# Last edge pass: counted tiles in fours that share 39 columns, rounds of three gathered and three counted chunks, keys made in the filter pass

### Which function is being tuned?

```python
def _L3_gnn_ref(x, edge_index, W1, b1, W2, b2):
    src = edge_index[0]
    dst = edge_index[1]
    agg = jax.ops.segment_sum(x[src], dst, num_segments=x.shape[0])
    h = (1.0 + EPS) * x + agg
    h = jnp.maximum(h @ W1 + b1, 0.0)
    return h @ W2 + b2
...
h = jnp.maximum(_layernorm(x, axis=-1), 0.0)
x = x + _L3_gnn_ref(h, edge_index, ...)
```

### What was edited?

Rounds have six chunks, three gathered and three counted: 16 rounds and two chunks left over. Four counted tiles share 39 columns of the counts, which begin at the first tile's first destination; the tiles begin at columns 0, 5, 12 and 18 of the share and are 39, 18, 18 and 21 columns wide. The blocks are the 49 that hold nodes, cut into four banks; for each bank four matmuls accumulate the share's four tiles, and ACT copies one bank (up to 507 columns) in one step. The product by counts is 147 matmuls of 234 columns for 24 tiles, and its result is added in six windows of 39 columns. One DVE instruction makes the low one-hots of four tiles. The keys, and a test that they fit (otherwise the wide path is taken), are made by `plan_counts` on DVE at the start of the filter pass, from two arrays loaded there. The load of the table no longer waits for numbers kept in its place.

```diff
-ROUND, GATHERED = 5, 3
+ROUND, GATHERED = 6, 3
+SHARE = 4
+SHARE_COLS = 39
+SHARE_FIRST, SHARE_WIDTH = (0, 5, 12, 18), (SHARE_COLS, 18, 18, 21)
...
+def plan_counts(v, k, m, planned, tile_first, tile_last, plan, fit):
+    T = rounds_of(k)[0] * ROUND * C
+    assert T * P <= k.E
+    ch = Chain(v, planned)
+    of_share = lambda t: t[:, 0:T].rearrange("p (g i) -> p g i", i=SHARE)
+    first, last = plan[0][:], plan[1][:]
+    ch.add(v.tensor_copy(first, tile_first[:]))
+    ch.step(v.tensor_copy(last, tile_last[:]))
+    begins = of_share(first)[:, :, 0:1].to_broadcast([P, T // SHARE, SHARE])
+    ch.step(v.tensor_tensor(of_share(last), of_share(last), begins, ALU.subtract))
+    at = tile_first[:].bitcast(F32)
+    ch.step(v.tensor_tensor(of_share(at), of_share(first), begins, ALU.subtract))
+    for i in range(SHARE):
+        part = of_share(last)[:, :, i]
+        ch.add(v.tensor_scalar(part, part, float(1 - SHARE_FIRST[i] - SHARE_WIDTH[i]), None, ALU.add))
+        part = of_share(at)[:, :, i]
+        ch.add(v.tensor_scalar(part, part, -float(SHARE_FIRST[i]), None, ALU.add))
+    ch.wait()
+    ch.add(v.tensor_reduce(fit[:, 0:1], last[:, 0:T], AX.X, ALU.max))
+    ch.step(v.tensor_reduce(fit[:, 1:2], at[:, 0:T], AX.X, ALU.min))
+    ch.add(v.tensor_scalar(fit[:, 0:1], fit[:, 0:1], 0.0, None, ALU.is_le))
+    ch.step(v.tensor_scalar(fit[:, 1:2], fit[:, 1:2], 0.0, None, ALU.is_ge))
+    ch.add(v.tensor_copy(fit[0:1, 3:4], m.narrow_i[:]))
+    ch.step(v.tensor_tensor(fit[:, 2:3], fit[:, 0:1], fit[:, 1:2], ALU.mult))
+    ch.step(v.tensor_tensor(fit[0:1, 2:3], fit[0:1, 2:3], fit[0:1, 3:4], ALU.mult))
+    ch.add(v.tensor_copy(m.fits_i[:], fit[0:1, 2:3]))
+    whole_no, valid = tile_last[:], plan[1][:]
+    ch.step(v.tensor_scalar(whole_no, m.src_idx[:], P - 1, None, ALU.bitwise_and))
+    ch.step(v.tensor_copy(m.low[:], whole_no))
+    ch.step(v.tensor_scalar(whole_no, m.src_idx[:], 7, None, ALU.logical_shift_right))
+    ch.step(v.tensor_copy(m.key[:], whole_no))
+    for i in range(SHARE):
+        part = of_share(m.key[:])[:, :, i]
+        ch.add(v.scalar_tensor_tensor(part, part, float(SHARE_WIDTH[i]), of_share(at)[:, :, i], ALU.mult, ALU.add))
+    ch.step(v.tensor_scalar(valid, m.place_f[:], float(W_NARROW), None, ALU.is_lt))
+    ch.step(v.tensor_tensor(m.key[:, 0:T], m.key[:, 0:T], m.place_f[:, 0:T], ALU.add))
+    ch.step(v.scalar_tensor_tensor(m.key[:], m.key[:], 1.0, valid, ALU.add, ALU.mult))
+    ch.step(v.tensor_scalar(m.key[:], m.key[:], -1.0, None, ALU.add))
...
 def mixed_sum_edges(nc, k, m, name, table):
-    NB, NC = k.NB, k.NC
-    COLS = NB * W_NARROW
-    PART = COLS // 2
-    L = 2 * C
-    HOTS = 4
+    NB = -(-k.N // P)
     GATHER = GATHERED
+    L = (ROUND - GATHER) * C
+    SHARES = L // SHARE
+    SUMS = SHARES * SHARE_COLS
+    COLS = NB * max(SHARE_WIDTH)
+    HOTS = 2 * SHARE
+    banks = [NB * n // SHARE for n in range(SHARE + 1)]
     rounds, rest = rounds_of(k)
-    slab = [NB * n // 4 for n in range(5)]
+    CUT = 44
+    slab = [0, 15, 30, CUT, NB]
     shares = [NB * 3 * n // (L - 1) for n in range(L)]
+    assert max(banks[n + 1] - banks[n] for n in range(SHARE)) * SHARE_COLS <= 512 and CUT * 2 * P <= NB * SUMS
...
-        counts = [sb(f"counts{b}", [P, NB, L * W_NARROW], BF16) for b in range(2)]
+        counts = [sb(f"counts{b}", [P, NB, SUMS], BF16) for b in range(2)]
         nodes = sb("nodes", [P, 3, NB, P], BF16)
-        whole = counts[1][:].rearrange("p n w -> p (n w)").bitcast(F32).rearrange("p (n d) -> p n d", d=P)
-        low, key = sb("low", [P, k.T], F32), sb("key", [P, k.T], F32)
-        whole_no = counts[0][:].rearrange("p n w -> p (n w)").bitcast(I32)[:, 0:k.T]
-        valid = counts[0][:].rearrange("p n w -> p (n w)").bitcast(F32)[:, k.T:2 * k.T]
+        whole_head = counts[1][:].rearrange("p n w -> p (n w)")[:, 0:CUT * 2 * P].bitcast(F32).rearrange("p (n d) -> p n d", d=P)
+        whole_tail = sb("whole_tail", [P, NB - CUT, P], F32)
+        whole = lambda q: whole_head[:, slab[q]:slab[q + 1], :] if q < 3 else whole_tail[:]
         number = sb("number", [P, COLS], F16)
-        number_i = counts[1][:].rearrange("p n w -> p (n w)").bitcast(I32)[:, 0:COLS]
+        number_i = counts[0][:].rearrange("p n w -> p (n w)").bitcast(I32)[:, 0:COLS]
         number_b = sb("number_b", [P, P], BF16)
-        low_hot = [sb(f"low_hot{n}", [P, P], BF16) for n in range(HOTS)]
-        key_hot = [sb(f"key_hot{n}", [P, COLS], BF16) for n in range(HOTS)]
+        low_hot = [sb(f"low_hot{n}", [P, SHARE, P], BF16) for n in range(HOTS // SHARE)]
+        key_hot = [sb(f"key_hot{n}", [P, NB * SHARE_WIDTH[n % SHARE]], BF16) for n in range(HOTS)]
...
-        count_ps = [ps(f"count{n}", [P, 2, 512]) for n in range(2)]
+        count_ps = [ps(f"count{n}", [P, 512]) for n in range(SHARE)]
...
-                sp.wait_ge(number_ready, 2)
-                sp.dma_start(whole, table.rearrange("(n p) d -> p n d", p=P)).then_inc(whole_loaded, 16)
-                sp.wait_ge(whole_loaded, 16)
+                blocks = table.rearrange("(n p) d -> p n d", p=P)
+                sp.dma_start(whole_head, blocks[:, 0:CUT, :]).then_inc(whole_loaded, 16)
+                sp.dma_start(whole_tail[:], blocks[:, CUT:NB, :]).then_inc(whole_loaded, 16)
+                sp.wait_ge(whole_loaded, 32)
...
-                            steps_of = ((10, 12, 13), (16, 17, 18), (21, 23, 24))[j]
+                            steps_of = ((12, 14, 16), (20, 22, 24), (28, 30, 32))[j]
                             gather_behind(pool, slots[r], idx[at.b][:, j * C:(j + 1) * C], s.gathered[r], table, s.idx_seen,
-                                          [(counted, at.n * L + (t + 3 - 2 * L)) for t in steps_of])
+                                          [(counted, at.n * L + (t + 1 + SHARE - 2 * L)) for t in steps_of])
...
-                            act.wait_ge(counted, at.n * L + t + 3)
-                            act.activation(counts[at.b][:, :, t * W_NARROW:(t + 1) * W_NARROW].rearrange("p (h n) w -> p h n w", h=2),
-                                           count_ps[t % 2][:, :, 0:PART].rearrange("p h (n w) -> p h n w", w=W_NARROW),
-                                           ACT.Copy).then_inc(count_free, 1)
+                            share, bank = t // SHARE, t % SHARE
+                            blocks = slice(banks[bank], banks[bank + 1])
+                            act.wait_ge(counted, at.n * L + (t + 1 + SHARE))
+                            place = count_ps[bank][:, 0:(banks[bank + 1] - banks[bank]) * SHARE_COLS]
+                            act.activation(counts[at.b][:, blocks, share * SHARE_COLS:(share + 1) * SHARE_COLS],
+                                           place.rearrange("p (n w) -> p n w", w=SHARE_COLS), ACT.Copy).then_inc(count_free, 1)
...
-                    ch = Chain(v, keys, 1)
-                    ch.step(v.tensor_scalar(whole_no, m.src_idx[:], P - 1, None, ALU.bitwise_and))
-                    ch.step(v.tensor_copy(low[:], whole_no))
-                    ch.step(v.tensor_scalar(whole_no, m.src_idx[:], 7, None, ALU.logical_shift_right))
-                    ch.step(v.tensor_copy(key[:], whole_no))
-                    ch.step(v.scalar_tensor_tensor(key[:], key[:], float(W_NARROW), m.place_f[:], ALU.mult, ALU.add))
-                    ch.step(v.tensor_scalar(valid, m.place_f[:], float(W_NARROW), None, ALU.is_lt))
-                    ch.step(v.scalar_tensor_tensor(key[:], key[:], 1.0, valid, ALU.add, ALU.mult))
-                    ch.step(v.tensor_scalar(key[:], key[:], -1.0, None, ALU.add))
...
                     def hots(at, t):
                         tile = at.n * (ROUND * C) + GATHER * C + t
-                        v.wait_ge(counted, 1 if at.static and at.n * L + t < HOTS - 2 else at.n * L + t + 3 - HOTS)
+                        if t % SHARE == 0 and not (at.static and at.n == 0 and t == 0):
+                            v.wait_ge(counted, at.n * L + t)
                         q = t % HOTS
-                        v.tensor_scalar(low_hot[q][:], number_b[:], low[:, ds(tile, 1)], None, ALU.is_equal).then_inc(hot_ready, 1)
-                        v.tensor_scalar(key_hot[q][:], number[:], key[:, ds(tile, 1)], None, ALU.is_equal).then_inc(hot_ready, 1)
+                        if t % SHARE == 0:
+                            v.tensor_tensor(low_hot[q // SHARE][:], number_b[:].unsqueeze(1).to_broadcast([P, SHARE, P]),
+                                            m.low[:, ds(tile, SHARE)].unsqueeze(2).to_broadcast([P, SHARE, P]), ALU.is_equal).then_inc(hot_ready, 1)
+                        v.tensor_scalar(key_hot[q][:], number[:, 0:NB * SHARE_WIDTH[q % SHARE]], m.key[:, ds(tile, 1)], None,
+                                        ALU.is_equal).then_inc(hot_ready, 1)
...
                     def windows_of(n, b, half):
-                        chunk = n * ROUND + GATHER + half
                         v.wait_ge(products, n + 1)
```

(102 more changed lines are left out.)

8 lines of the change are left out of this document (4 added, 4 removed).

### What did one profiled run look like?

The page is one execution under the profiler, slowest core; times in us unless marked ns, Lnnn a source line. Parts: engine busy times, 40 slices in busy tenths (PEclk is TensorE's granted clock), DMA queues, the critical chain, the costliest instruction groups (busy, mean ns, idle before and its releaser), DMA issues. The chain is left out here.

```text
span 4206.8 us, 77142 instructions
## 1 busy us (share of the span) xinstructions
PE 3638.6 (86%) x20694; PEld 3000.7 (71%) x20695; DVE 2146.0 (51%) x6675; ACT 1406.1 (33%) x1987; POOL 2780.8 (66%) x2916
## 2 busy tenths in 40 slices
PE   3749999998579999999997868898888875999997
PEld 1539999998448888888887846565655553777776
DVE  4864444444555555555556744454544445444442
ACT  2310000000241111111114756666667654444442
POOL 4767777777347777777751047777777765777772
PEclk9755555555675555555557987778778776999998
DMA  4742222222463333232323153333333322111112
GB/s 146 241 125 54 54 54 54 54 54 54 118 235 80 80 78 80 78 80 77 80 60 99 45 150 101 106 109 104 106 104 109 108 76 68 52 52 51 51 51 53
DMA packets 259340, 371.46 MB, mean 88 GB/s; under 512 B 53950, under 2 KB 180469, under 8 KB 258933
## 3 DMA queue, kind: packets, MB, share of 16 engines
q0 software_dynamic: 90624, 185.78, 17.1%
q1 hardware_dynamic: 161001, 176.11, 13.8%
q10 hardware_dynamic: 7440, 6.55, 0.5%
HBM read 322.48 MB, written 45.75 MB: 88 GB/s over the span
## 5 line engine op out<-in xcount | busy, mean ns | idle before, releaser
L922 POOL DMA_INDIRECT m_rows<-table,e_idx x1048 | 1004.5, 959 | 329.6 <-issue 290.7
L922 POOL DMA_INDIRECT m_hT<-table,e_idx x560 | 529.9, 946 | 169.6 <-issue 146.6
L922 POOL DMA_INDIRECT e_rows<-table,e_idx x480 | 462.4, 963 | 144.7 <-issue 139.6
L1305 PE MATMUL e_agg<-e_weights,m_ones 128*128 128x32 f32 x1568 | 481.6, 401 | 0.0
L1305 PEld LDWEIGHTS e_agg<-e_weights,m_ones 128*128 128x128 f32 x1568 | 428.3, 333 | 0.0
L922 POOL DMA_INDIRECT m_more<-table,e_idx x336 | 318.4, 948 | 102.0 <-issue 85.6
L1631 PE MATMUL e_out<-e_counts,e_nodes 128*128 128x256 bf16 x2964 | 382.6, 279 | 0.0
L2195 PE MATMUL e_x<-e_key,e_rows_T 128*128 x1568 | 373.9, 420 | 2.5 <-DMA e_key<-key_dram 2.5
L1473 ACT ACTIVATE e_counts<-e_count 128x832 bf16<-128x832 f32 x304 | 262.4, 864 | 318.6 <-PE e_count L1624 318.6
L2195 PEld LDWEIGHTS e_x<-e_key,e_rows_T 128*128 128x128 f32 x1568 | 352.3, 330 | 9.7 <-issue 7.3
L1782 PE MATMUL e_z<-e_edge,e_w 128*128 128x512 f32 x392 | 256.4, 789 | 113.0 <-DVEq L1967 96.8
(11 more groups left out here) (349 smaller groups left out, 6936.6 us busy)
## 6 DMA issues: line engine op xcount, KB each, us to landing
e_edge<-edge_T SPq DMA_DIRECT2D x98, 512.0 KB
lu_place<-lo_dram SPq DMA_DIRECT2D x49, 512.0 KB, 4.5
e_key<-key_dram SPq DMA_DIRECT2D x98, 256.0 KB
m_rows<-table,e_idx POOLq DMA_INDIRECT x1088, 2.5
key_dram<-key_out SPq DMA_DIRECT2D x13, 1024.0 KB, 4.7
m_hT<-table,e_idx POOLq DMA_INDIRECT x608, 2.5
e_rows<-table,e_idx POOLq DMA_INDIRECT x528, 2.6
table<-m_rows SPq DMA_DIRECT2D x26, 256.0 KB, 2.3
```

The lines of the kernel that those rows point to most:

```text
L922: pool.indirect_dma_start(rows[:, t, :], None, table, bass.IndirectOffsetOnAxis(ap=idx[:, t:t + 1], axis=0)).then_inc(landed[t * len(lande ...
L1305: ins = pe.matmul(to[:, 1:3, cols], m.ones[:], both[:, t, :, :], start=False, stop=(t == C - 1))
```

### How fast was the old version?

| | |
|---|---|
| time, median of three runs | 4212.73 us |
| the profiled execution: its own time, span of its records | 4209.2 us, 4206.8 us |
| PE, POOL, DVE, ACT busy over the span | 86%, 66%, 51%, 33% |
| filter pass: first product, last product of an edge chunk | 2460.6 us, 3435 us |
| last edge pass: first record | 3491.9 us |
| DVE, eight instructions on keys, 128x784, one after the other | 3494.2 to 3499.8 us; 0.57 to 0.98 us each |
| ACT, first split of the table (it waited for the load) | 3510.1 us |
| ACT split, DVE subtraction of a quarter of the table | 1.6 us, 1.9 us, 12 of each |
| first and last matmul of the product by counts | 3550.6 us, 4126.7 us |
| ACT copy of the counts of a tile, 128x832 | 864 ns |
| DVE one-hots of a counted tile, 128x128 and 128x832 | 285 ns and 447 ns |
| in the filter pass, first read of a product by DVE | 2467.8 us |

### Faster or slower?

Change in run time: -1.3%.

The kernel after takes 4153.24 us (median of four runs, 4152.16 to 4159.47) where the kernel before takes 4212.43 us (four runs): the ratio is 0.9866, with a 95% interval of 0.9849 to 0.9883. That is 59 us less.

A forecast was written before the change was run, and what follows sets the result against it. GpSimd's gathers bound the last pass before, TensorE after: round 0 to 3551 us, fifteen rounds of 34.7 us to 4071, end near 4092 against 4138.2 + 3.6 before; gain 48 us, loads perhaps 3 us, so 4168 us, range 4145 to 4194.

The forecast's parts named there:

- The main cause: Last edge pass: the same 24 gathers serve a round with 24 counted tiles, so 16 rounds replace 19; gain 48 us.
- Which engine sets the round, before and after: Last edge pass: GpSimd before, about 30.7 us with TensorE at 30 us; TensorE after, at 34.7 us.
- The length of a round: Last edge pass after the change: 34.7 us, from builds, product, sums and waits for one-hots; fifteen rounds take 520 us.
- Builds: TensorE in a round after: 1176 columns where there were 832, about 0.5 us each, 12.0 us for 24.
- Sums: TensorE in a round: three sums of 2.0 us and some 0.4 us of issue each, staying near 7.2 us.
- the 0.4 us of "issue": TensorE in a round: some 0.4 us added to each of three sums of 2.0 us.
- the 0.7 us for late one-hots: TensorE in a round after the change: some waits for one-hots, 0.7 us of the 34.7 us.
- The start of the pass: Last edge pass: round 0 stays with the splits and subtractions and should end near 3551 us.
- The end of the pass: Last edge pass: after 4071 us the last product and two sums add 20 us, ending near 4092 us.
- The filter pass: Its start: an estimated 17 us of DVE for the plan, absorbed because GpSimd's issue sets the pace, eight slots ahead.
- The 3 us given for the two new loads: Filter pass start: the plan's two loads may cost 3 us.
- The strongest rival: Last edge pass: TensorE's granted clock falls from 0.97 towards 0.79, round about 42 us, time about 4275 us; slower overall 0.05.

### Why was the prediction right, and where its sizes were off?

The prediction said 4168 us, between 4145 and 4194 us; 4153 us was measured. The main cause is the one it named: a round gathers as before and carries a sixth chunk. Before the change the rounds of the last pass were set by GpSimd, which issues 24 gathers of 0.94 + 0.30 us and an index copy in each, 31.1 us for five chunks; after it a round has the same 24 gathers for six chunks and TensorE sets it, at 33.5 us. So 18 rounds of 31.07 us (559 us) became 15 of 33.49 us (502 us). The proofs: leaving a third of the product out of the kernel before changed nothing (ratio 1.0003), leaving one gather of eight out gave 45 us; and the new column layout with the old rounds of five lost the whole gain (ratio 1.003), although TensorE was then idle for 13 us in 100. The shared columns save nothing by themselves. They make room for 24 counted tiles in a product of 234 columns, where 16 took 256.

**Which engine sets the round, before and after.** GpSimd before and TensorE after: right both times. In the kernel after, leaving one gather of eight out moved nothing (33.51 us a round), and TensorE's rounds take 33.0 to 33.6 us from the second on. But the prediction had TensorE 4 us above GpSimd (34.7 and 30.7 us), and it is 0.7 us: GpSimd's own round grew to 32.8 us, and its gathers are seen waiting for the wider one-hots on VectorE (40 of the 47 that begin inside one end 0.80 to 0.85 us after its end). With a third of the product left out TensorE gained 2.4 us of a possible 5.0 us a round, most of it while the gathers still ran ahead. Had the rounds got much shorter, this overlooked term would have shown in the time.

**The length of a round.** Forecast 34.7 us, measured 33.5 us, which is worth 18 us over 15 rounds and is the largest term that was off. Builds (24 of 0.50 to 0.54 us, 12.2 us) and the product (15.05 us) were sized right. Sums were put at 7.2 us and are 3 x 1.97 = 5.9 us, with 0.1 us ahead of each: the 0.4 us of "issue" added to each were found in the rounds of the kernel before, in which TensorE waited for gathers, and went with the waiting. And the 0.7 us for late one-hots was not there: TensorE is busy 100.00 of 100 us.

**The start of the pass.** Round 0, in which the table is split into its three parts, was expected to end where it did before (3551 us). It ended later: the first matmul of the product comes 70.0 us into the pass and not 58.7 us, 11.3 us in the other direction. The timeline of DVE in the kernel after shows it:

```profile
3514.67 2.16 DVE L1561 TENSOR_TENSOR e_counts<-e_counts,e_nodes 128x1920 f32<-128x1920 f32 x1 [3.55 <-ACT e_nodes L1509]
3516.74 0.68 DVE L1569 TENSOR_TENSOR e_low_hot<-e_number_b,m_low 128x512 bf16<-128x512 bf16 x1
...
3527.53 2.16 DVE L1561 TENSOR_TENSOR e_counts<-e_counts,e_nodes 128x1920 f32<-128x1920 f32 x1 [3.55 <-ACT e_nodes L1509]
3529.61 0.68 DVE L1569 TENSOR_TENSOR e_low_hot<-e_number_b,m_low 128x512 bf16<-128x512 bf16 x1
...
3540.59 2.16 DVE L1561 TENSOR_TENSOR e_counts<-e_counts,e_nodes 128x1920 f32<-128x1920 f32 x1 [3.55 <-ACT e_nodes L1509]
```

In round 0 ACT splits the table between its copies of counts, and DVE subtracts what was split between its one-hots. A build now needs the one-hots of all four tiles of a share, and ACT's next copy needs that build: the two engines go in step, share by share, with 3.55 us of DVE idle each time. That this order is the cause is read from the waits; no kernel with another order was run. The eight more builds of a round lie in this stretch too, and make about half of it: with the new layout but rounds of five, 16 builds, the first matmul of the product came 64.0 us into the pass, so of the 11.3 us 5.3 are there without them and 6.0 come with them.

**The end of the pass.** Forecast as 20 us from the lone product to the last sum's end, measured 21.5 us. From the start of the lone product to the next phase 11.4 us were gained: the leftover chunks are two and not three, their gathers are in time (the last sum waited 4.97 us for rows before, and waits for none now), and the product is 2 us shorter.

**The filter pass.** That it absorbs the new key work of VectorE at its start (17 us estimated, 15.2 us in the trace) was right: with 12 us more of DVE work at its start the kernel took 4157 us, ratio 0.9868 against 0.9866. The 3 us given for the two new loads can't be told from none: the kernel before with the loads alone has a ratio of 1.0009 (1.0000 to 1.0018).

**The keys.** Nothing was counted for taking them out of the last pass, and nothing came: the kernel before with that and the early load alone has a ratio of 0.9997. They lay beside the 16 us in which ACT waits for the table.

**The way to the other side.** The strongest rival was that TensorE's granted clock would fall towards 0.79, which would have made the time 4275 us. The opposite happened: the granted clock rose from a mean of 0.97, with some time at the 1.2 GHz level, to 1.00, the 2.4 GHz level all the time. It goes with the waiting for gathers in these runs: in the kernel before with a third of the product left out and TensorE idle for 9 us in 100 it was 0.85, and in it with one gather of eight left out and no idle time 1.00. It doesn't follow the idle time closely: the kernel before with two loads more had 1.00 in a stretch with 5.5 us idle in 100.

In all, the forecast was 15 us too high. The round lengths make 18 us of that, the start takes back 13 us (the pass also began 2.6 us later), the end 1 us. The other 11 us lie in the frame of the sum: the ends were read in one profile, whose own time was 3.5 us below the median that they were subtracted from; 3 us were added for the loads; the gain of 49.8 us was given as 48; and the phases behind the last sum were 1.5 us shorter.

### What carries over to other kernels?

Count the records of a helper engine against the round: 24 gathers x 1.25 us and 1.1 us around the index copy were the round of 31.1 us, and that engine was "75% busy" on the page, because 0.30 us ahead of each gather isn't counted as busy. When two engines are within a few per cent of each other, taking work from one gives little more than the distance to the other (2.2 us a round of the 3.7 us taken from GpSimd in the kernel before); a change pays that raises the work done for each unit of the engine that sets the pace, here chunks for each 24 gathers. After it, look at the new limit at once: a first tile of 18 columns instead of 39, with the last tile built second, took another 34 us off. And read each engine's pace from its own records: the mean length of a round mixes stretches where an engine that runs two rounds ahead lives on its lead with stretches where it sets the pace. With a third of the product left out the mean was 31.1 us, while GpSimd took 32.7 us a round throughout.

### What did the hardware show beyond that?

- A wide one-hot on DVE (128x1911, bf16 out, 0.70 us) lengthens the gather that GpSimd issues beside it, from 0.94 us to 1.33 us; six of them in a round, in a kernel whose DVE is busy 43% of the time, cost 14.5 us in all. The Trainium skill, page "SBUF — State Buffer", section "SBUF: two separate sides", says that DVE in a two-port mode and GpSimd share a port pair under an exclusive lock, so that descriptors for GpSimd's DMAs can't be written meanwhile. The trace agrees that the gather waits: 60 of 68 gathers that begin inside such a one-hot end 0.80 to 0.87 us after its end, and the one of 1.33 us, which began with 0.52 us of the one-hot's 0.70 us left, took 0.39 us longer. No run here shows in which port mode the one-hot ran.
- In the lone product by counts, the starts of the 156 matmuls of 256 columns before are 109.1 ns apart, and those of the 147 of 234 columns after 101.8 ns, 2.5 and 4.3 ns above columns over 2.4 GHz. The Trainium skill, page "TensorE: Matmul & The Clock Gate", section "Wait — 56ns, not 53.3ns?", gives about 2.5 ns on top for each matmul. The first agrees, the second is higher; its cause is open.
